# A two-layer gated cross-attention kernel on eight cores: small products moved into attention, one scale instruction for four tiles, another order between the layers

### What does this kernel compute?

```python
x = x + tanh(g_xattn[0]) * xattn0(layernorm(x), ctx, ctx)
x = x + tanh(g_ffn[0])   * ffn0(layernorm(x), gate_w, up_w, down_w)
x = x + tanh(g_xattn[1]) * xattn1(layernorm(x), ctx, decay, W_in, b_in, W_out, b_out, gamma, beta)
x = x + tanh(g_ffn[1])   * ffn1(layernorm(x), packed fp4 weights and scales)

def xattn0(q, k, v):                      # attention over features, 512 x 512 per sequence
    attn = softmax(einsum('bsd,bse->bde', q, k) / sqrt(dk), axis=1)
    return einsum('bde,bse->bsd', attn, v)

def mx_dequant(t):                        # blocks of 32 along the last dimension
    scales = maximum(max(abs(blocks)) / 448, 1e-30)
    return fp8_e4m3(blocks / scales) * scales

def ffn0(x, gate_w, up_w, down_w):        # inner width 2048; all three weights and h are quantised
    h = silu(mx_dequant(x) @ mx_dequant(gate_w).T) * (mx_dequant(x) @ mx_dequant(up_w).T)
    return mx_dequant(h) @ mx_dequant(down_w).T

def xattn1(Z, kv, decay, ...):            # a decayed scan over ctx, then a mean over its steps
    states = scan(s = sigmoid(decay) * s + kv_t @ W_in.T + b_in)
    y = Z + mean(states @ W_out.T + b_out)        # one summary row per sequence
    return layernorm(y) * gamma + beta

def ffn1(x, ...):                         # inner width 1408, fp4 weights with scales for groups of 128
    y = (silu(x @ gate.T) * (x @ up.T)) @ down.T
    return y / sqrt(mean(y * y) + 1e-6)
```

### Which lines change?

The mean-state and summary products run in slots 9, 11 and 12 instead of after slots 12, 15 and 16, in other PSUM banks, and wait for less. From slot 17 on, the four tiles of a quad (one hidden, three weight tiles) write their maxima side by side into a free `up` bank, and one instruction makes their 64 scales and one their 64 inverses. The weight tiles' maxima are taken a few slots earlier, and there are eight weight buffers instead of seven. One of the two remainders in four slots becomes a low on VectorE. The order of all queues after the slots is rewritten in part: the last hidden tiles, the fp4 decodes and the second layer's normalisations.

```diff
--- before.py
+++ after.py
@@ -100,7 +100,7 @@
     group_end = {g[-1]: k for k, g in enumerate(groups)}
     last_group = {units[g[-1]][1]: k for k, g in enumerate(groups)}
 
-    S0 = 13
+    S0, STATES = 13, 9
     PER = 4
     A0 = 1
     ATTEND_LAG = 2
@@ -147,7 +147,11 @@
     slot_of = {n: s for s, n in item_at.items()}
     NQ = len(items)
     PE_LOW = 10
-    low_by_pe = set(range(PE_LOW)) | {item_at[s] for s in range(S0 + PER, T0 - PER) if (s - S0) % PER in (1, 3)}
+    low_by_pe = set(range(PE_LOW)) | {item_at[s] for s in range(S0 + PER, T0 - PER) if (s - S0) % PER == 3}
+
+    quads = [[item_at[s] for s in range(S0 + PER * (k + 1), S0 + PER * (k + 2)) if s in item_at] for k in range(U1 - 1)]
+    quad_of = {n: (k, j) for k, quad in enumerate(quads) for j, n in enumerate(quad)}
+    alone = {n: i for i, n in enumerate(n for n in range(len(items)) if n not in quad_of)}
 
 
     turned_in = {}
@@ -173,10 +177,11 @@
         minus_ident = sbuf("minus_identity", [P, P], F32R)
         minus_half = sbuf("minus_half", [P, 4])
         W0 = [sbuf(f"mx_weights0_{s}", [P, DB, CW], F32R) for s in ("hi", "lo")]
-        NL, NA, NSC = 7, 3, 5
+        NL, NA, NSC, NQS = 8, 3, 5, 3
         L = sbuf("w_tiles", [P, NL, D])
         A = sbuf("rounders", [P, NA, D], BF16)
         scale = sbuf("mx_scales", [P, NSC, NS])
+        quad_scale, quad_inverse = sbuf("quad_scales", [P, NQS, PER * NS]), sbuf("quad_inverses", [P, 2, PER * NS])
         XE = sbuf("x_quantised", [P, NT, D])
         XT = [sbuf(f"xT_{s}", [P, NT, DB, P], F32R) for s in ("hi", "lo")]
         stats, mv = sbuf("ln_stats", [P, 2 * B, ST, 6]), sbuf("mean_var", [P, 2 * B, ST, 2])
@@ -235,7 +240,7 @@
         pG, pU, pY = bank[0], [bank[2], bank[3]], [bank[4], bank[5]]
         pV, pT = [bank[6], bank[1]], bank[7]
         pS, pO = [bank[0], bank[2], bank[3]], [bank[4], bank[5]]
-        p_weights, p_cw, p_states, p_summary = bank[4], bank[5], bank[2], bank[5]
+        p_weights, p_cw, p_states, p_summary = bank[4], bank[5], bank[3], bank[0]
         pR, p3Y = [bank[0], bank[1], bank[2], bank[7]], [bank[3], bank[6], bank[4], bank[5]]
 
 
...
@@ -316,6 +323,16 @@
 
             return values_bank(n)[:, D - 2 * NS:D - NS]
 
+        def quad_maxima(k):
+
+            return pU[(k - 1) % 2][:, 0:NS * len(quads[k])]
+
+        def scale_of(n):
+            if n in quad_of:
+                k, j = quad_of[n]
+                return quad_scale[:, k % NQS, j * NS:(j + 1) * NS]
+            return scale[:, alone[n] % NSC]
+
         def fp4_hi(b):
             if b < DED:
                 return ded_hi[b]
@@ -534,6 +551,9 @@
 
             def inverse_of(n):
 
+                if n in quad_of:
+                    k, j = quad_of[n]
+                    return quad_inverse[:, k % 2, j * NS:(j + 1) * NS]
                 return values_bank(n)[:, D - NS:D]
 
             def hidden(u):
@@ -549,23 +569,51 @@
                     dve.wait_ge(w_loaded[i % NL], turns(i, NL))
                 else:
                     dve.wait_ge(x_normed, i + 1)
-                wait(dve, scale_ready, n - 1)
+                if n in quad_of:
+                    k, j = quad_of[n]
+                    if k:
+                        dve.wait_ge(rounded, quads[k - 1][0] + 1)
+                    else:
+                        dve.wait_ge(states_ready, 1 + DB)
+                    dve.tensor_reduce(quad_maxima(k)[:, j * NS:(j + 1) * NS], blocks_of(n), AX.X, ALU.max,
+                                      apply_absolute_value=True).then_inc(quad_maxima_ready, 1)
+                    return
+                wait(dve, scale_ready, alone[n] - 1)
                 wait(dve, rounded, n - 1)
                 dve.tensor_reduce(maxima_of(n), blocks_of(n), AX.X, ALU.max, apply_absolute_value=True).then_inc(maxima_ready, 1)
 
             def scales_of(n):
-                dve.wait_ge(maxima_ready, n + 1)
+                dve.wait_ge(maxima_ready, alone[n] + 1)
                 wait(dve, dequantised, n - NSC + 1)
-                dve.tensor_scalar(scale[:, n % NSC], maxima_of(n), 1.0 / FP8_MAX, SCALE_MIN, ALU.mult, ALU.max).then_inc(scale_ready, 1)
+                dve.tensor_scalar(scale_of(n), maxima_of(n), 1.0 / FP8_MAX, SCALE_MIN, ALU.mult, ALU.max).then_inc(scale_ready, 1)
 
             def inverses(n):
-                dve.wait_ge(scale_ready, n + 1)
+                dve.wait_ge(scale_ready, alone[n] + 1)
 
                 wait(dve, rounded, n if n and values_bank(n) is values_bank(n - 1) else n - 1)
-                dve.reciprocal(inverse_of(n), scale[:, n % NSC]).then_inc(inverse_ready, 1)
+                dve.reciprocal(inverse_of(n), scale_of(n)).then_inc(inverse_ready, 1)
+
+            def quad_scales(k):
+                width = NS * len(quads[k])
+                dve.wait_ge(quad_maxima_ready, quads[k][-1] - quads[0][0] + 1)
+                if k >= NQS:
+                    dve.wait_ge(dequantised, quads[k - NQS][-1] + 1)
+                dve.tensor_scalar(quad_scale[:, k % NQS, 0:width], quad_maxima(k), 1.0 / FP8_MAX, SCALE_MIN,
+                                  ALU.mult, ALU.max).then_inc(quad_scale_ready, 1)
+
+            def quad_inverses(k):
+                width = NS * len(quads[k])
+                dve.wait_ge(quad_scale_ready, k + 1)
+                if k >= 2:
+                    dve.wait_ge(values_ready, quads[k - 2][-1] + 1)
+                dve.reciprocal(quad_inverse[:, k % 2, 0:width], quad_scale[:, k % NQS, 0:width]).then_inc(quad_inverse_ready, 1)
 
             def scaled_values(n):
-                dve.wait_ge(inverse_ready, n + 1)
+                if n in quad_of:
+                    dve.wait_ge(quad_inverse_ready, quad_of[n][0] + 1)
+                    dve.wait_ge(rounded, n - 1)
+                else:
+                    dve.wait_ge(inverse_ready, alone[n] + 1)
                 dve.tensor_tensor(values_bank(n)[:].rearrange("p (k i) -> p k i", i=BLOCK), blocks_of(n),
                                   inverse_of(n).unsqueeze(2).to_broadcast([P, NS, BLOCK]), ALU.mult).then_inc(values_ready, 1)
 
@@ -738,7 +786,8 @@
             between[3].append(ctx_weighted)
             for b in range(B):
                 after_values[OUT_SLOT[b] + 1] = [lambda b=b: add_out(b), lambda b=b: ln_stats(B + b)]
-            end[S0 - 3], end[S0], end[S0 + 4] = [weigh_bias], [mean_states], [summary_rows]
+            end[STATES - 2].append(weigh_bias)
+            end[STATES + 1], after_values[S0] = [mean_states], [summary_rows]
             ln_stats(0)
             decay_row()
             maxima(0)
@@ -746,16 +795,28 @@
             inverses(0)
             state_weights()
 
+            maxima_in = {}
+            for k, quad in enumerate(quads):
+                first = S0 + PER * (k + 1)
+                maxima_in.setdefault(first - 3, []).extend(quad[1:2])
+                maxima_in.setdefault(first - 2, []).extend(quad[2:4])
+
             def slot(s):
                 now, following = item_at.get(s), item_at.get(s + 1)
+                if following in quad_of:
+                    following = None
                 if now is not None:
                     scaled_values(now)
                 for body in between.get(s, ()):
                     body()
                 if s in product_at:
                     hidden(product_at[s])
+                    if product_at[s] < len(quads):
+                        maxima(index[("h", product_at[s])])
                 if following is not None:
                     maxima(following)
+                for n in maxima_in.get(s, ()):
+                    maxima(n)
                 for n in turned_in.get(s, ()):
                     if n not in low_by_pe:
                         low(n)
@@ -763,19 +824,21 @@
                     body()
                 if following is not None:
                     scales_of(following)
-                alone = now is None or values_bank(now) is not values_bank(following if following is not None else now)
-                if following is not None and alone:
+                apart = now is None or values_bank(now) is not values_bank(following if following is not None else now)
+                if following is not None and apart:
                     inverses(following)
+                if product_at.get(s, len(quads)) < len(quads):
+                    quad_scales(product_at[s])
+                    quad_inverses(product_at[s])
                 if now is not None:
                     round_(now)
-                if following is not None and not alone:
+                if following is not None and not apart:
                     inverses(following)
                 for body in end.get(s, ()):
                     body()
 
-            for s in range(T0):
+            for s in range(T0 - 1):
                 slot(s)
-
 
             def quantise(q):
 
@@ -791,28 +854,34 @@
                 norm_stats(q, k)
                 norm_mean_var(q, k)
 
+            hidden(LATE[0])
+            maxima(hidden_of[0])
```

(76 more changed lines are left out.)

### Where does the old version spend its time?

One profiled execution on the slowest core, in us unless ns is written; L12 is line 12 of the kernel. 1 busy time (PEld: TensorE's weight loads), 2 busy tenths in 40 slices (PEclk: granted clock), 3 DMA queues, 4 the chain that ended last, 5 costly groups with the idle time before them and its releaser, 6 DMA issues. The chain is left out here.

```text
span 371.8 us, 5049 instructions; the slowest of 8 cores (365.2 to 371.8 us)
## 1 busy us (share of the span) xinstructions
PE 319.1 (86%) x1430; PEld 244.6 (66%) x1430; DVE 317.9 (85%) x647; ACT 229.5 (62%) x409; POOL 224.6 (60%) x244
## 2 busy tenths in 40 slices
PE   1779868899599999999999998987377799999983
PEld 0667646765477777777777776765265677687862
DVE  2879997779989999999999987889859699999873
ACT  2697865565567777787767874324223468677732
POOL 3766936646678887888877984454635311434343
PEclk9988995679899999999999999999876899999998
DMA  5992221100123722132221100110000102321003
GB/s 161 285 313 100 70 62 28 31 29 28 43 72 86 244 58 76 65 87 61 70 69 58 30 0 0 38 36 2 0 2 0 35 1 57 51 62 47 0 0 115
DMA packets 15188, 23.89 MB, mean 64 GB/s; under 512 B 2101, under 2 KB 5941, under 8 KB 15160
## 3 DMA queue, kind: packets, MB, share of 16 engines
q1 hardware_dynamic: 15160, 23.57, 21.7%
HBM read 22.51 MB, written 1.05 MB: 63 GB/s over the span
## 5 line engine op out<-in xcount | busy, mean ns | idle before, releaser
L894 POOL TENSOR_TENSOR w_tiles<-w_tiles,rounders 128x512 f32<-128x512 f32 x48 | 55.9, 1164 | 34.1 <-ACT rounders L1077 33.8
L65 PE MATMUL bank<-mx_weights_hi,xT_hi 128*128 128x512 f32 x128 | 55.5, 434 | 0.0
L896 POOL TENSOR_TENSOR w_tiles<-w_tiles,mx_scales 128x512 f32<-128x512 f32 x48 | 50.4, 1049 | 3.8
L65 PE MATMUL bank<-mx_weights_lo,xT_hi 128*128 128x512 f32 x128 | 52.0, 406 | 0.0
L65 PE MATMUL bank<-mx_weights_hi,xT_lo 128*128 128x512 f32 x128 | 51.8, 405 | 0.0
L1077 ACT ACTIVATE rounders<-w_tiles 128x512 bf16<-128x512 f32 x48 | 30.2, 630 | 24.4 <-DVE w_tiles L575 24.4
L1072 ACT ACTIVATE rounders<-bank 128x512 bf16<-128x512 f32 x68 | 40.2, 591 | 7.3 <-DVE bank L569 7.2
L65 PE MATMUL bank<-mx_weights_hi,hT_hi 128*128 128x512 f32 x96 | 40.3, 420 | 4.3 <-DVE hT_lo L581 2.8
L920 POOL TENSOR_TENSOR up_sums<-up_sums,up_parts 128x512 f32<-128x512 f32 (+1 forms) x14 | 15.0, 1069 | 40.8 <-DVE fp_words L611 30.8
L1313 PE MATMUL bank<-identity,w_tiles 128*128 128x128 f32 x192 | 31.1, 287 | 9.2 <-DVE hT_lo L581 4.3
L65 PE MATMUL bank<-mx_weights_hi,hT_lo 128*128 128x512 f32 x96 | 38.4, 400 | 0.0
(11 more groups left out here) (154 smaller groups left out, 813.9 us busy)
## 6 DMA issues: line engine op xcount, KB each, us to landing
w_tiles<-in_w_tiles SPq DMA_DIRECT2D x48, 256.0 KB, 2.6
fp_words<-in_fp_packed SPq DMA_DIRECT2D x11, 192.0 KB, 2.4
fp_scales_bc<-in_fp_down_scales SPq DMA_DIRECT2D x11, 128.0 KB, 3.1
x_residual<-in_x SPq DMA_DIRECT2D x2, 512.0 KB, 6.1
ctx_tiles<-in_ctx SPq DMA_DIRECT2D x2, 512.0 KB, 9.3
ctx_transposed<-in_ctxT SPq DMA_DIRECT2D x2, 512.0 KB, 12.1
W_inT_sb<-in_W_inT SPq DMA_DIRECT2D x1, 1024.0 KB
W_outT_sb<-in_W_outT SPq DMA_DIRECT2D x1, 1024.0 KB
```

What stands on the lines that cost most here:

```text
L65: mm = pe.matmul(out, stationary[a], moving[b], start=first and n == 0, stop=last and n == 2)
L894: pool.tensor_tensor(v, v, A[:, n % NA], ALU.subtract).then_inc(unrounded, 1)
L896: pool.tensor_tensor(blocks, blocks, scale[:, n % NSC].unsqueeze(2).to_broadcast([P, NS, BLOCK]), ALU.mult).then_inc(dequantised, 1)
```

### What were the times without the change?

| what | value |
|---|---|
| median of the runs | 371.49 us |
| profiled execution, own time | 373.61 us |
| its span (slowest of the cores) | 371.8 us |
| TensorE busy | 319.1 us (86%) |
| VectorE busy | 317.9 us (85%) |
| ScalarE busy | 229.5 us (62%) |
| GpSimd busy | 224.6 us (60%) |
| summary products (L1279) | 1.88 us for the first four, 1.45 us for the next three |
| one reciprocal of a 128 x 1 column, L510 | 157 ns |
| TensorE's longest wait for ScalarE's high part in attention (L1090) | 2.7 us |
| TensorE's wait for GpSimd's hidden tile between the layers (L896) | 4.5 us |
| fp4 decode of block 1 on VectorE (L599, L606, L611, L619), and all starts of it | 239.46 to 241.97 us; 1.56 and 1.35 us for the last two, 0.56 and 0.75 us elsewhere |

### Faster or slower?

Change in run time: +3.9%.

The kernel takes 385.51 us (median of 4 runs, 384.74 to 386.86) against 371.5 us before: ratio 1.0386, 95% interval 1.0345 to 1.0427. It is slower by 14 us. The profiled execution took 386.02 us.

A forecast was written before the change was run, and what follows sets the result against it. TensorE was taken as busy throughout at 70 to 80 us, both TensorE and VectorE as full from 160 us, neither between the layers. 371.5 - 4.5 - 5.5 - 1 = 360.5 us, between 353 and 368.

The forecast's parts named there:

- The small products during attention: Before the first unit: moving mean-state and summary products to slots 9 to 12 gains 4.5 us, capped by VectorE's idle 7 us.
- this work may keep the clock up: Slots 9 to 12: products placed in TensorE's gaps there may also keep its clock up; no size given.
- The quads: Paired stretch, 12 quads: TensorE's and VectorE's limits both fall by about 0.45 us a quad, 5.5 us gained.
- Between the layers: Last hidden tiles start earlier, but the second decode before hidden tile 1 shifts 2.2 us of VectorE: 1 us gained.
- The strongest way to the other side: No gain, about 370 us: products hold TensorE's queue in attention, shared scale makes weight tiles wait, reordering costs what it gives.

### Why was the prediction wrong?

The prediction forecast 360.5 us, a gain of 11 us; the kernel took 385.51 us, a loss of 14 us. In what follows a unit is one step of the first feed-forward, and a quad is the work of one unit on one hidden and three weight tiles; the period of a quad is the time from one unit to the next.

**The main cause: the inverses moved to SBUF.** The prediction counted the instructions that the quads remove on VectorE and took the scaled values as unchanged. This step failed: it put at nothing what the new place of an operand costs. VectorE multiplies each 128 x 512 tile, which lies in SBUF, by its inverses; they lay in PSUM before and lie in SBUF after, since one wide reciprocal makes them for four tiles. With both inputs in SBUF the multiplication waits for GpSimd's instruction in work: 1.074 us instead of 0.685 for the weight tiles. Three of these a quad make 1.17 us, more than the whole saving in scales and reciprocals (4 x (0.169 + 0.261) - 0.215 - 0.553 = 0.95 us), while a further low part, 0.69 us, was added to VectorE. So a quad went from 11.31 to 12.17 us on every core. With the inverses back in PSUM, one reciprocal a tile, the changed kernel took 376.79 us, 8.7 us of the 14. With nothing but the inverses moved to SBUF, the old kernel took 379.1 us, 7.7 us more. With GpSimd's instructions cut to 32 columns, the multiplications took 0.693 us though both inputs lay in SBUF. The Trainium skill, "SBUF — State Buffer", section "Who interferes with whom", states that a VectorE instruction with two SBUF inputs contends with a GpSimd instruction that reads SBUF, and that one with at most one SBUF input, outside the two-port performance modes, does not. This case's traces agree: 0.69 us with no GpSimd instruction beside it and up to 1.55 with one, and never over 0.70 on core 4 with the inverses back in PSUM.

The kernel before already showed such a wait. On core 7 two VectorE instructions of an fp4 decode, both with two SBUF inputs, ran beside GpSimd:

```profile
240.31 1.56 DVE L611 SCALAR_TENSOR_TENSOR fp_words<-fp_words,fp_magnitudes 128x384 int32<-128x384 int32 x1
241.97 1.35 DVE L619 SCALAR_TENSOR_TENSOR fp_values<-fp_words,fp_scales_bc 128x512 f32<-128x512 fp8e5 x1
...
240.29 1.17 POOL L894 TENSOR_TENSOR h_quantised<-h_quantised,rounders 128x512 f32<-128x512 f32 x1 [2.45 <-ACT rounders L1077]
241.53 1.25 POOL L896 TENSOR_TENSOR h_quantised<-h_quantised,mx_scales 128x512 f32<-128x512 f32 x1
```

The ten others of each kind on that core took 0.55 to 0.56 and 0.68 to 0.69 us (the table of the time before has 0.75 for these), also where a GpSimd instruction on a few columns ran beside them. So the difference was known before the prediction was made, but the prediction drew nothing from it.

**The small products during attention: forecast 4.5 us gained, measured 2.0 us lost.** With this move alone the kernel took 373.43 us. The step that failed is that TensorE's full stretch at 70 to 80 us sets the time and attention has room. TensorE works through its queue in order, and on one late core attention's last output came at 64.72 instead of 61.73 us (1.4 us later in the mean of the eight cores); behind it TensorE now idled, and its clock was 0.69 instead of 1.00 at 100 to 110 us. The prediction's remark that this work may keep the clock up held only in part: on core 7 of the changed kernel the clock rose from 0.53 to 0.83 at 70 to 80 us, but fell from 1.00 to 0.84 at 80 to 90 us, where TensorE now had gaps, and unit 0 came at 84.72 instead of 84.87 us. That 0.53 was also the lowest of the eight cores, the others had 0.66 to 0.84 there. The prediction named this loss as a way to the other side, but only as large as the gain.

**The quads: forecast 5.5 us gained, measured nothing** once the inverses are in PSUM (371.29 us with the quads alone, ratio 0.9981). That VectorE's load falls was right: the wide instructions cost 0.553 and 0.215 us, near the estimates of 0.6 and 0.3, and VectorE's busy time fell by 0.23 us a quad even without the wide reciprocal. TensorE's was mis-sized: the prediction took 0.25 to 0.48 us a quad for the matmul that goes, and its busy time fell by 0.10. That the period follows the loads was wrong: 11.27 us a quad where it was 11.31. With the wide reciprocal in and GpSimd's instructions cut to 32 columns, VectorE's busy time fell by 0.42 us and the quad took 11.10 us, so that about 0.2 of the forecast 0.45 us a quad is the most that these runs show. TensorE has a matmul less, but the weight loads of its transposes waited 15.5 us in 100 instead of 8.3. The program has one PSUM bank for all transposed tiles, and the next transpose waits until the low part is read from it; with the low part on VectorE, this wait goes through the busiest queue. That this wait is the bank's is read from the program, as the trace names no releaser there; no run tried a second bank, so that what holds the period at 11.27 us is argued and not shown.

**Between the layers: forecast 1 us gained, measured 3.2 us lost.** With the old order after the last slot the changed kernel took 382.32 us. The prediction saw that the second fp4 decode now stands ahead of the next hidden tile, but not that the low part of the hidden tile before it stands behind both decodes: TensorE waited 2.99 us for it, and behind that wait its clock was at 0.50, its level of 1.2 GHz, from 247 to 249 us. It also priced this decode at 2.2 us, and it took 3.25, as one of its instructions, with two SBUF inputs, took 1.69 us beside GpSimd instead of 0.56. And the idle time between the layers was read from 270 to 290 us, of which 15.55 us lie behind the fp4 layer's first product, at 274.45 us on that core.

The parts add up: 8.7 us for the inverses, 3.2 for the late order and 2.0 for the products make 13.9 of 14.0 us, and the quads alone make no difference. That they meet so closely is partly luck, as the interval of the changed kernel's time is itself 3 us wide (1.0345 to 1.0427 of 371.5 us).

The strongest way to the other side was put at 370 us, made of the right places in two of three parts; the range ended at 368. It counted orders and waits between queues, and nothing in it looked at where the operands lie, which is where most of the time went.

### What carries over to other kernels?

When a change moves a small operand from PSUM to SBUF, look at every large VectorE instruction that reads it beside another SBUF operand, and at what GpSimd does at that time: here 64 columns of inverses in SBUF cost more than the six short instructions that were saved. An instruction whose duration varies from one place to another in the profile before (0.56 and 1.56 us here) asks for an explanation before anything is built on it. Before summing what two busy engines save, follow the tile through both: a bank that they pass back and forth can keep the period where it is. Work moved into the gaps of an in-order queue delays all behind it, and leaves a gap where it stood.

### What did the runs show of the hardware that had not been expected?

The wait is mutual. A VectorE multiplication with two SBUF inputs that began 0.65 us before the end of GpSimd's instruction ended 0.56 us after that end, and the next GpSimd instruction was recorded as 1.74 us instead of 1.30, or 1.38 instead of 1.05 (1.30 and 1.05 in the kernel before). The durations of both engines in the profile contain this wait, so that it never shows as idle time.

On two of the eight cores the granted clock was lower through the whole stretch of the units in the changed kernel. Core 2, busy time by stretch, TensorE first and the clock behind GpSimd's column:

```profile
160.00:190.00 30.00, 30.00 (x133) 23.75 (x132) 28.12 (x45) 20.23 (x37) 26.74 (x22) 0.81 0.23 70
```

The matmuls started 0.26 us apart instead of 0.23, yet a quad took 12.17 us as on the cores at full clock, so TensorE did not set it. TensorE was busy throughout from 100 to 190 us there, and its clock of 0.81 lies between its levels of 1.2 and 2.4 GHz. What lowered it is open.
